# Transposing the normalised tokens by DMA in place of TensorE

## The edit

The transposes on TensorE and their evictions on VectorE and ScalarE are gone. ScalarE issues DMA transposes from `xn` to `xnT` and `xn2T`, SBUF to SBUF, four of 256 KB per tile and layer: the first group after the relu of block 9, the second after the last relu of the tile. TensorE waits for their landing before the projection and before the up projection. VectorE normalises for the second layer only when the first group has landed. Banks 6 and 7 are counted anew.

```diff
--- before.py
+++ after.py
@@ -37,7 +37,6 @@
 
 
 RSTD_AT = 7
-T1_AT = 10
 PROJ_AT = 14
 WO_AT = 20
 
@@ -125,17 +124,14 @@
 
     pb = [nc.alloc_psum_tensor(f"pb{i}", [128, TT], F32) for i in range(8)]
 
-    def bank_bf16(i):
-        return pb[i][:].bitcast(BF16).rearrange("p (c n) -> p c n", n=128)
-
     sem = {}
     for name in [
         "sml", "cst", "woc_lo", "xi0", "xi1", "x0", "x1", "x2", "out0", "out1", "out2",
         "wc0", "wc1", "wc2", "wc3", "st0", "st1",
         "init", "ident", "gt_mm", "gt_ev", "wod", "woc_mm", "woc_hi", "woc_sub",
         "w_abs", "w_sc", "w_rc", "w_dg", "w_rnd", "tern", "s_b", "wt", "wev", "wevd",
-        "bn1", "ag1", "lg1", "rs1", "ln1", "t1", "ev1", "proj", "but", "e1", "sg", "ax",
-        "scan", "carry", "hb", "wo", "mix", "bn2", "ag2", "lg2", "rs2", "ln2", "t2", "ev2",
+        "bn1", "ag1", "lg1", "rs1", "ln1", "t1", "proj", "but", "e1", "sg", "ax",
+        "scan", "carry", "hb", "wo", "mix", "bn2", "ag2", "lg2", "rs2", "ln2", "t2",
         "fc", "relu", "r2", "pj", "scl", "fin",
     ] + ["wl%d" % k for k in range(8)] + ["wo32_%d" % k for k in range(DCH)]:
         sem[name] = nc.alloc_semaphore(name)
@@ -152,7 +148,7 @@
 
 
     def misc(j, k):
-        return 6 + (17 * j + k) % 2
+        return 6 + (9 * j + k) % 2
 
 
     def fc_bank(i, hc):
@@ -299,7 +295,7 @@
             sc.wait_ge(sem["proj"], j + 1)
             if j >= 1:
                 sc.wait_ge(sem["scan"], j)
-            sc.activation(out=e1t[:], in_=pb[misc(j, 4)][32:32 + NS, :], func=AF.Exp,
+            sc.activation(out=e1t[:], in_=pb[misc(j, 0)][32:32 + NS, :], func=AF.Exp,
                           bias=nbt, scale=-1.0).then_inc(sem["e1"])
 
         def gate_out(j):
@@ -313,10 +309,16 @@
                 sc.wait_ge(sem["wo"], j * 2 * SUB)
             sc.activation(out=hb[0:NS, :], in_=but[:], func=AF.Copy).then_inc(sem["hb"])
 
-        def evict2(j, t):
-            sc.wait_ge(sem["t2"], j * SUB + t + 1)
-            sc.activation(out=xn2T[:, :, t * 128:(t + 1) * 128], in_=bank_bf16(misc(j, 13 + t)),
-                          func=AF.Copy).then_inc(sem["ev2"])
+
+        def turn1(j, t):
+            sc.wait_ge(sem["ln1"], j * SUB + t + 1)
+            sc.dma_start(out=xnT[:, :, t * 128:(t + 1) * 128], in_=xn[:, t],
+                         transpose=True).then_inc(sem["t1"], 16)
+
+        def turn2(j, t):
+            sc.wait_ge(sem["ln2"], j * SUB + t + 1)
+            sc.dma_start(out=xn2T[:, :, t * 128:(t + 1) * 128], in_=xn[:, t],
+                         transpose=True).then_inc(sem["t2"], 16)
 
         def scale_wo(dc):
             sc.wait_ge(sem["wo32_%d" % dc], 16)
@@ -357,6 +359,8 @@
         sc.preload_act_table_set("natural_log_exp_and_others")
         sc.wait_ge(sem["sml"], 64)
         inv_std(0, "ag1", "lg1", "rs1")
+        for t in range(SUB):
+            turn1(0, t)
         for dc in range(4):
             scale_wo(dc)
         gate_in(0)
@@ -374,7 +378,7 @@
         for p in range(8):
             evict_w(0, p)
         for t in range(SUB):
-            evict2(0, t)
+            turn2(0, t)
         for i in range(NT):
             for hc in range(HCH):
                 sc.wait_ge(sem["fc"], i * HCH + hc + 1)
@@ -388,6 +392,11 @@
                 if i + 1 < NT:
                     if hc == RSTD_AT:
                         inv_std(i + 1, "ag1", "lg1", "rs1")
+                    if hc == RSTD_AT + 2:
+                        if i + 1 == 1:
+                            sc.wait_ge(sem["wo"], 2 * SUB)
+                        for t in range(SUB):
+                            turn1(i + 1, t)
                     if hc == PROJ_AT:
                         gate_in(i + 1)
                     if hc == PROJ_AT + 1:
@@ -396,6 +405,8 @@
                         state_cast(i + 1)
             if i + 1 < NT:
                 inv_std(i + 1, "ag2", "lg2", "rs2")
+                for t in range(SUB):
+                    turn2(i + 1, t)
             if i == 0:
                 for kc in range(HCH):
                     if kc % 8 == 0:
@@ -404,26 +415,14 @@
                     for g, p in PIECES_B[kc]:
                         if not by_vector(g, p):
                             evict_w(g, p)
-            if i + 1 < NT:
-                for t in range(SUB):
-                    evict2(i + 1, t)
 
     def tensor_prog(te):
-        def trans1(j, t):
-            te.wait_ge(sem["ln1"], j * SUB + t + 1)
-            if t >= 2:
-                te.wait_ge(sem["ev1"], j * SUB + t - 1)
-            elif j >= 1:
-                te.wait_ge(sem["ev2"], j * SUB + t - 1)
+        def proj(j):
+            te.wait_ge(sem["t1"], (j + 1) * SUB * 16)
+            if j >= 1:
+                te.wait_ge(sem["mix"], j * 2 * SUB - 1)
             for dc in range(DCH):
-                mm = te.transpose(bank_bf16(misc(j, t))[:, dc],
-                                  xn[:, t, dc * 128:(dc + 1) * 128], ident[:])
-            mm.then_inc(sem["t1"])
-
-        def proj(j):
-            te.wait_ge(sem["ev1"], (j + 1) * SUB)
-            for dc in range(DCH):
-                mm = te.matmul(pb[misc(j, 4)][0:48, :], wbt_b[:, dc], xnT[:, dc],
+                mm = te.matmul(pb[misc(j, 0)][0:48, :], wbt_b[:, dc], xnT[:, dc],
                                start=(dc == 0), stop=(dc == DCH - 1))
             mm.then_inc(sem["proj"])
 
@@ -436,23 +435,12 @@
                 te.wait_ge(sem["e1"], j + 1)
             if g >= 2:
                 te.wait_ge(sem["mix"], j * 2 * SUB + g - 1)
-            out = pb[misc(j, 5 + g)]
+            out = pb[misc(j, 1 + g)]
             for dc in range(DCH):
                 te.matmul(out[:], xnT[:, dc, t * 128:(t + 1) * 128],
                           wo_b[:, dc, oh * TT:(oh + 1) * TT], start=(dc == 0), stop=False)
             te.matmul(out[:], hb[:, t * 128:(t + 1) * 128], woc_b[:, oh * TT:(oh + 1) * TT],
                       start=False, stop=True).then_inc(sem["wo"])
-
-        def trans2(j, t):
-            te.wait_ge(sem["ln2"], j * SUB + t + 1)
-            if t >= 2:
-                te.wait_ge(sem["ev2"], j * SUB + t - 1)
-            else:
-                te.wait_ge(sem["mix"], j * 2 * SUB + 7 + t)
-            for dc in range(DCH):
-                mm = te.transpose(bank_bf16(misc(j, 13 + t))[:, dc],
-                                  xn[:, t, dc * 128:(dc + 1) * 128], ident[:])
-            mm.then_inc(sem["t2"])
 
         def weight_piece(g, p):
             if p == 0:
@@ -498,8 +486,6 @@
             te.matmul(pb[4][0:NS, :], fbT_b[:], uT_b[:, j * TT:(j + 1) * TT],
                       start=True, stop=True).then_inc(sem["gt_mm"])
         te.wait_ge(sem["ident"], 2)
-        for t in range(SUB):
-            trans1(0, t)
         proj(0)
         te.wait_ge(sem["sml"], 64)
         te.wait_ge(sem["init"], 2)
@@ -517,10 +503,8 @@
             wo(0, g)
         for p in range(8):
             weight_piece(0, p)
-        for t in range(SUB):
-            trans2(0, t)
         for i in range(NT):
-            te.wait_ge(sem["ev2"], (i + 1) * SUB)
+            te.wait_ge(sem["t2"], (i + 1) * SUB * 16)
             for hc in range(HCH):
                 hs = hc // 4
                 n = (i - 1) * NHS + hs
@@ -543,8 +527,6 @@
                     for g, p in PIECES[hc]:
                         weight_piece(g, p)
                 if i + 1 < NT:
-                    if T1_AT <= hc < T1_AT + SUB:
-                        trans1(i + 1, hc - T1_AT)
                     if hc == PROJ_AT:
                         proj(i + 1)
                     if WO_AT <= hc < WO_AT + 2 * SUB:
@@ -574,9 +556,6 @@
                     if i == 0 and oh == 0:
                         for g, p in PIECES_B[kc]:
                             weight_piece(g, p)
-                if oh == 0 and i + 1 < NT:
-                    for t in range(SUB):
-                        trans2(i + 1, t)
 
     def vector_prog(ve):
         def moments(j, t, bn):
@@ -592,6 +571,8 @@
 
         def normalize(j, rs, ln):
             ve.wait_ge(sem[rs], j + 1)
+            if ln == "ln2":
+                ve.wait_ge(sem["t1"], (j + 1) * SUB * 16)
             for t in range(SUB):
                 ve.tensor_scalar(out=xn[:, t], in0=x_s[:, j % NX, t], scalar1=mv[:, t, 0:1],
                                  scalar2=mv[:, t, 1:2], op0=ALU.subtract,
@@ -603,25 +584,18 @@
             else:
                 ve.wait_ge(sem["x%d" % (j % NX)], 16 * ((j + 1) // NX))
             if j >= 1:
-                ve.wait_ge(sem["t2"], j * SUB)
+                ve.wait_ge(sem["t2"], j * SUB * 16)
                 ve.wait_ge(sem["ln2"], j * SUB)
             for t in range(SUB):
                 moments(j, t, "bn1")
             aggregate(j, "bn1", "ag1")
-
-        def evict1(j, t):
-            ve.wait_ge(sem["t1"], j * SUB + t + 1)
-            if j == 1 and t == 0:
-                ve.wait_ge(sem["wo"], 2 * SUB)
-            ve.tensor_copy(out=xnT[:, :, t * 128:(t + 1) * 128],
```

(9 more changed lines are left out.)

## What the kernel has to compute

```python
# x: (16, 2048, 1024) f32
def attn(x):                          # N = 16 states
    delta = sigmoid(x @ W_t.T + b_t) * 0.99 + 0.01
    Bu = x @ W_b.T + b_b
    A_exp = exp(A * delta)
    h = scan(h = A_exp * h + Bu)      # along the sequence
    y = h @ W_c.T + b_c + x * D
    return y @ W_o.T + b_o

def ffn(x):                           # hidden 4096, ternary weights with a scale per row
    h = bitlinear(x, w_fc) + gate * (x @ v.T @ fast_b.T @ u.T)
    r = maximum(h, 0)
    return bitlinear(r * r, w_proj)

x = x + attn(layernorm(x))
x = x + ffn(layernorm(x))
```

## Baseline

| | |
|---|---|
| median of 3 runs | 1320.31 us (1319.42 to 1360.46) |
| profiled execution, time | 1318.49 us |
| its span, slowest core | 1316.9 us (cores 1312.0 to 1316.9 us) |
| granted TensorE clock, cores | 0.963 to 0.968 |
| TensorE matmul busy | 1182.4 us, 90% |
| VectorE busy | 528.0 us, 40% |
| ScalarE busy | 346.2 us, 26% |
| chain that ended last | PE 84%, DVE 7%, issue 4%, ACT 2%, DMA 2% |
| 512 to 574 us (up projection) | PE busy 60.96 us, clock 1.00, DMA share 0.54 |

### Its profile

How to read it: one execution, slowest core, us unless ns; L and a number is a source line. 1 busy time by engine, 2 the same in 40 slices (tenths; PEclk the granted TensorE clock), 3 DMA queues, 4 the chain that set the end, 5 groups by cost and what they waited for, 6 DMA issues and landing times.

```text
span 1316.9 us, 15878 instructions; the slowest of 8 cores (1312.0 to 1316.9 us)
## 1 busy us (share of the span) xinstructions
PE 1182.4 (90%) x5884; PEld 536.4 (41%) x5884; DVE 528.0 (40%) x869; ACT 346.2 (26%) x609; POOL 31.5 (2%) x56
## 2 busy tenths in 40 slices
PE   1758879848899999999999999999999999999996
PEld 0224333324444444444444444444434444444442
DVE  2557655546444413542254226412642164312111
ACT  0416655666312111311031103101321122112300
POOL 0000000000000000000000000000000000000000
PEclk9978879979899999999999999999999999999998
DMA  9305544545344203520262007210721042104101
GB/s 269 124 1 193 191 160 134 194 152 193 130 124 164 96 0 98 190 72 25 69 207 77 33 32 224 82 48 0 239 82 64 0 160 97 64 1 160 32 1 64
DMA packets 30925, 139.79 MB, mean 106 GB/s; under 512 B 5217, under 2 KB 5217, under 8 KB 22642
## 3 DMA queue, kind: packets, MB, share of 16 engines
q1 hardware_dynamic: 20754, 100.75, 23.3%
q0 software_dynamic: 10096, 38.02, 8.9%
HBM read 113.85 MB, written 25.17 MB: 106 GB/s over the span
## 4 chain that ended last, share of the span: by engine, by line
PE 84%; DVE 7%; issue 4%; ACT 2%; DMA 2%; DVEq 0%; POOL 0%; ACTq 0%; POOLq 0%; SPq 0%
PE pb L538 33%; PE pb L569 33%; PE pb L441 8%; DVE stage L711 2%; PE pb L480 2%; PE pb L478 2%; PE pb L443 1%; DMA wbt_b<-wbtT 1%; PE pb L509 1%; PE pb L426 1%; PE pb L486 1%; PE pb L419 1%; ACT xn2T L318 1%; ACT nt L332 1%; PE pb L453 1%
## 5 line engine op out<-in xcount | busy, mean ns | idle before, releaser
L538 PE MATMUL pb<-xn2T,fc_st 128*128 128x512 bf16 x2048 | 469.6, 383 | 8.0 <-ACT r2b L381 6.2
L569 PE MATMUL pb<-pj,r2b 128*128 128x512 fp8e4 x2048 | 449.6, 380 | 2.6 <-DVE x_s L665 1.7
L381 ACT ACTIVATE r2b<-pb 128x512 bf16<-128x512 f32 x256 | 152.0, 596 | 580.5 <-PE pb L538 580.4
L569 PEld LDWEIGHTS pb<-pj,r2b 128*128 128x128 bf16 x2048 | 199.9, 98 | 239.7 <-issue 5.3
L538 PEld LDWEIGHTS pb<-xn2T,fc_st 128*128 128x128 bf16 x2048 | 194.6, 99 | 246.7 <-issue 35.6
L662 DVE TENSOR_TENSOR pb<-pb,sbc 128x512 f32<-128x512 f32 x64 | 44.3, 692 | 360.3 <-PE pb L569 360.3
L653 DVE TENSOR_TENSOR r2b<-r2b 128x2048 bf16<-128x2048 bf16 x64 | 78.1, 1220 | 137.8 <-ACT r2b L381 135.9
L441 PE MATMUL pb<-wo_b,xnT 128*128 128x512 bf16 x512 | 124.7, 388 | 5.0 <-DMA woc_b<-lo_s 4.5
L643 DVE TENSOR_TENSOR x_s<-pb,x_s 128x512 f32<-128x512 f32 x64 | 44.2, 691 | 100.2 <-PE pb L443 98.4
L584 DVE BATCH_NORM_STATS2 bst<-x_s 128x6 f32<-128x512 f32 x128 | 79.8, 680 | 5.1 <-PE pb L453 1.8
L441 PEld LDWEIGHTS pb<-wo_b,xnT 128*128 128x128 bf16 x512 | 49.9, 99 | 66.9 <-issue 11.6
(11 more groups left out here) (69 smaller groups left out, 412.0 us busy)
## 6 DMA issues: line engine op xcount, KB each, us to landing
fc_st<-wfc_sc SPq DMA_DIRECT2D x56, 1024.0 KB, 4.9
stage<-wfc SPq DMA_DIRECT2D x32, 512.0 KB, 8.5
stage<-wpj SPq DMA_DIRECT2D x32, 512.0 KB, 7.7
yout<-x_s POOLq DMA_DIRECT2D x32, 512.0 KB, 4.5
x_s<-xin POOLq DMA_DIRECT2D x6, 2048.0 KB, 15.3
wfc_sc<-fc_st POOLq DMA_DIRECT2D x8, 1024.0 KB, 4.8
wo<-woT SPq DMA_DIRECT2D x8, 512.0 KB, 13.2
x_s<-xin SPq DMA_DIRECT2D x4, 512.0 KB, 7.0
```

The source lines that it names most:

```text
L381: sc.activation(out=r2b[:, hc], in_=pb[fc_bank(i, hc)][:], func=AF.Relu).then_inc(sem["relu"])
L538: mm = te.matmul(pb[fc_bank(i, hc)][:], w[:, dc, (hc % 4) * 128:(hc % 4 + 1) * 128], xn2T[:, dc], start=(dc == 0), stop=(dc == DCH - 1))
L569: mm = te.matmul(pb[pj_bank(i, oh, t)][:], r2b[:, kc, t * 128:(t + 1) * 128], pj8[:, oh, kc], start=(kc == 0), stop=(kc == HCH - 1))
```

## Expected

TensorE was taken to bound the steady tiles. From 1320 us, 38 us saved over seven tiles, 21 us added by ScalarE's issues and 9 us at the start gave about 1312, put at 1314 us, range 1280 to 1385.

## On the chip

The kernel now needs 9.7% more time.

The changed kernel takes 1453.79 us (median of 4 runs, 1437.36 to 1467.99) against 1319.87 us; the ratio is 1.0975, with a 95% interval of 1.085 to 1.11. It is slower by about 134 us. In some executions of either kernel a die runs slower by itself, whatever the kernel; without those it is 1449.87 us against 1319.42 us, 130 us, and the ratio above and all times given for the experiments leave such executions out too. The profiled execution has a span of 1456.2 us on its slowest core (1416.9 to 1456.2 us), at a granted clock of 0.907 to 0.921 (before: 0.963 to 0.968).

A forecast was written before the change was run, and what follows sets the result against it.

The forecast's parts named there:

- TensorE bounds the steady tiles, so what is taken from it shortens the end unless a new wait takes its place: Steady tiles: TensorE 90% busy, chain on it for 84% of the span; removing 512 transposes takes out 41.7 us of work.
- The gain was put at 2.2 us per tile: First group, up projection: four blocks each 0.45 us shorter without transposes, and the projection's wait 0.4 us less.
- ScalarE may stand about 3.4 us before TensorE does: After block 9 of the up projection: two banks let TensorE run on until it needs the relu of block 10.
- 1.6 us for an issue where copies press together, 6.4 us for four, a stall of 3 us per tile: First group's issues after block 9, priced by plain copies: ScalarE stands 6.4 us, TensorE some 3 us per tile, 21 us in all.
- their mean share of a stage of 62 us, 0.54: Slow-side case: weight loads were taken to hold the DMA engines 54% of the stage where the first group's transposes go.
- The second group is free and gives 3.2 us per tile: Seam between down projection halves: 3.2 us per tile without a product goes; transposes have about 28 us to land.
- 8 to 12 us more at the start, less 2 to 4: Tile 0: four transposes in series before its projection and before its up projection add 8 to 12 us, less 2 to 4 removed.
- Strongest way to the slow side: Each tile's projection waits 8 to 12 us if a transpose occupies DMA engines 4 us or more beside weight loads; 1380 us.

## Afterwards

### Why the prediction was wrong

**The main cause.** The forecast was 1314 us, range 1280 to 1385, and the kernel took 1453.8 us after 1319.9 us. It became 130 to 134 us slower. The larger part, 99 of 139 us between the profiled spans, lies in the up projections of tiles 1 to 6 (35 lie in the start and tile 0), because the four DMA transposes for the first layer are issued by ScalarE in the middle of the up projection, at the moment when the DMA engines are full. The issues took 16.6 to 24 us in five of the six middle up projections, and ScalarE, which works in order, had the relus behind them. TensorE stood 14 to 22 us per tile there. Over the six tiles the stands make 95.5 us, the slower clock of the products behind them 13.5 us, and some 11 us were gained. Issued from SyncE instead, where no relu stands behind them, the same transposes gave a kernel of 1367.1 us in place of 1449.9 us, 83 us less. With the 2 MB token load moved behind them, and ScalarE still the issuer, it was 1394.3 us, 56 us less. The two overlap: both take away the same stand, by its two conditions.

**TensorE bounds the steady tiles, so what is taken from it shortens the end unless a new wait takes its place: right.** Where a middle up projection had neither a hold nor a wait for data (tile 6 with SyncE as issuer, on every core) the stage fell from 77.4 to 75.6 us. The gain was put at 2.2 us per tile and is 1.8.

**ScalarE may stand about 3.4 us before TensorE does: somewhat too much.** With the token load moved and the weight loads at one eighth of their bytes the issues held it 5.43 us and TensorE stood 2.98 us, so about 2.5 us were free.

**1.6 us for an issue where copies press together, 6.4 us for four, a stall of 3 us per tile: this step failed, and it decided the outcome: the four took 16.6 to 24 us in five of six tiles, and TensorE stood 95.5 us in all instead of 21.** Alone, an issue takes 1.23 to 1.32 us, less than taken. Beside loads it took up to 11.7 us. The 1.6 us was the mean of eight plain 512 KB copies issued in a row at the start, of which single ones took 0.50 to 3.18 us. Plain copies are no measure here: each of the 56 plain 1 MB weight loads of the changed kernel took 0.32 to 0.33 us to issue, also where the engines were full and the transposes beside them took 6 us to issue. A transpose goes out in about 1,056 packets, a 1 MB load in about 144; whether that is the reason was not tried. How full the engines are at that point could have been read: the prediction took their mean share of a stage of 62 us, 0.54. The stretch from 530 to 545 us of the kernel before, 40 slices with busy tenths, says otherwise:

```profile
DMA  6699889889999994989699999987000000000000
...
q1 hardware_dynamic: 288, 2.10, 37.7%
q0 software_dynamic: 331, 1.29, 28.5%
```

Up to 540.5 us the engines are nearly full with the weight loads (q1) and the token load (q0), and then idle. The change puts the transposes at 531 us, into the full part. In the changed kernel, from 581 to 600 us, the transposes' queue had 40.4% of the engines, the weights 47.6% and the tokens 20.6% (shares by the times that the packets took; the sum passes 100%, so these times overlap):

```profile
DMA  9999899999895989991112152687979999699994
...
q1 hardware_dynamic: 288, 2.10, 47.6%
q10 hardware_dynamic: 4224, 1.05, 40.4%
q0 software_dynamic: 310, 1.20, 20.6%
```

**The clock was not in the sum.** Behind a stand of 3.0 us the granted clock was 0.50, and the next 24 products took 2.9 us more; behind 14.1 us it was 2.7 us more. Not each time: with the loads out of the way, behind six stands of 3.0 to 4.2 us it was 0 to 2.9 us more, 9.2 us beside 19.8 us of stand. So even with hardly a load beside them, four issues in a row made each stage 79 to 82 us, not less than the 77.4 of before. The granted clock of all cores fell from 0.963-0.968 to 0.907-0.921.

**The second group is free and gives 3.2 us per tile: free, yes, but it gives 1.2 us.** The transposes stood where TensorE would have waited for VectorE to evict the banks; 1.7 us of that wait came to light, and the down projections went from 58.5 to 57.3 us. Over the six steady seams that is 7 us, not 19.

**8 to 12 us more at the start, less 2 to 4: too small.** The first up product came 20 us later, and the two stages of tile 0 took 14 us more. With the second group alone turned by DMA the kernel lost 18 us, all of it at the start and in tile 0: four issues took 17.4 us beside the weights' loads, and in the up projection after it the same products were busy 11 us longer at a lower clock.

**Strongest way to the slow side: transposes share the DMA engines with the weight loads and the projection waits 8 to 12 us, 1380 us: the right resource, the wrong place for the wait.** In the changed kernel the projection of a middle tile waited for nothing; the product before it waited for the relu. With SyncE as issuer the projection waited 2.5 to 5.3 us.

**What a transpose costs the DMA engines was not in the sum either.** The Trainium skill, "Advanced Engine Details and Errata", section "X-Bar Transpose (TRN2)", says that such transposes are as fast as ordinary DMAs, at 350 to 400 GB/s for a core. These traces disagree: with nothing much beside them, four transposes, 1.05 MB together, took 5.4 us to issue, which makes an estimate of about 195 GB/s, with the DMA engines at a share of 0.8, and over the whole kernel a megabyte took 2.5 times the engine time of SyncE's loads. The Trainium skill, "DMA: Bandwidth & Descriptors", section "Issuing engines are not separate DMA queues", says that DMAs from all issuers end on the same 16 engines and interleave. The traces agree: the hold fell from 16.6-24 us to 6-10.5 us when the tokens, another issuer's load, were moved away. It adds that the time to initiate a DMA is usually small beside the DMA itself; in this kernel it was the main cost.

**What stays open.** Why the up projection of tile 0 runs at a lower clock throughout after a late start was seen, not tested. With the token load moved and the weight loads cut to one eighth the profiled span is 48.4 us longer than before: 20.6 us at the start, 16.4 us in the stages of tile 0 and 19.2 us in the up projections 1 to 6, less 7 us in the down projections. What part of the first two comes from the first group and what from the second was tried for the second alone. No run has SyncE as issuer and the token load moved together, which the two results suggest as the next step; and why the wait for the data differs between cores with SyncE as issuer (core 6 had nearly none) wasn't looked into.

### What to carry to other kernels

Before an in-order engine with urgent work is made to issue DMA transposes, look at how busy the DMA engines are in the very stretch where the issues will fall, in slices of a microsecond and not as the mean of a stage. The transposes' issues took longer the more the engines carried (5.4 us for four, 6 to 10.5, 16.6 to 24), and all that stands behind them waited too; the issue of a plain load in the same stretch doesn't tell, it took 0.32 us. Give such issues to a queue with nothing urgent behind it and keep large loads out of the way, and then ask when the data lands: taking the hold away exposed a wait for the data of 5 us. Price a stand of TensorE with the slow clock that may follow: 3 us cost between 3 and 6 here.

### What the runs showed of the hardware

- Issuing a DMA transpose of 128x1024 bf16 from SBUF to SBUF held the issuer's queue for 1.23 to 1.32 us when the engines carried hardly anything else, and for up to 11.67 us when they were full. Four in a row took 5.4 us in the first case, the same from ScalarE and SyncE. A plain 1 MB load took 0.32 us to issue in the full stretch.
- The transposes' 16.79 MB took 67,584 packets, about 1,056 each, and 9.1% of the engines' time; a megabyte cost 2.5 times that of SyncE's loads of 512 KB to 2 MB.
- After a stand of only 3.0 us TensorE was at 0.50 of its clock (1.2 GHz) from 576.7 to 582 us, and back at 1.00 in the stretch from 600 us on. After other stands of 3.0 and 3.7 us in the same run the clock stayed at 1.00.
